# Splitting the probability-times-value matmuls of a fused attention kernel into three parts, and moving one normalisation and one exponential on ScalarE

## The chip, the cores and the metric

The kernel runs on one core of a Trainium2 chip. The metric is the device time of one execution in microseconds; the time of the kernel before is the median of three runs.

## The reference, cut to what matters

Eight sequences of 1024 rows of 256 numbers go through one pre-norm layer: windowed attention with 16 heads of 16 numbers, then a second product with the signs of a weight matrix.

```python
q = (x @ Wq.T + bq).reshape(B, S, N_HEADS, D_K)       # k and v alike
scores = jnp.einsum('bqhd,bkhd->bhqk', q, k) * SCALE
mask = (j <= i) & (j >= i - 128)
scores = jnp.where(mask, scores, -10000.0)
attn = jax.nn.softmax(scores, axis=-1) + 1e-09
ctx = jnp.einsum('bhqk,bkhd->bqhd', attn, v).reshape(B, S, D_MODEL)
y = ctx @ Wo.T + bo
# around it
x = x + attention(_layernorm(x))
x = x + einsum('bsi,oi->bso', _layernorm(x), sign(weight))
```

## The kernel before, in words

The 8 x 1024 rows are 64 tiles of 128 rows, eight to a sequence; two neighbouring tiles are a pair. The kernel is a software pipeline of slots, one for each tile, plus four at the end. Each engine has its own function `slot(b, t)`, an order written out by hand; the engines meet only by semaphores. In the slot of tile (b, t) the kernel does work for several tiles, each at its own stage (`parts`, from L200): the scores and exponentials of tile t itself, the row maxima of tile t+3 (`mx`), the transpose of the maxima of tile t+2 (`nm`), the product of probabilities with values of tile t-1 (`pv`), the output projection of tile t-3 (`op`) and the second layer of tile t-4 (`ff`). What is done by pairs alternates. An **even slot** (t = 0, 2, 4, 6) has the k projection of a pair (`k`) and the first layer norm of the pair six tiles on (`ln`); an **odd slot** has that pair's transpose (`t1`, L844) and the q and v projections (`tqv`).

TensorE's slot has eight `scores(b, t, f)`, f = 0 to 7, two matmuls each, which alternate between two banks of PSUM: fill f may start when the exponential f-2 has read its bank, so fill 1 of a slot waits for exponential 7 of the slot before. Between them stand the other parts. Before the change the order is: scores 0, maxima part 0 (`max_scores`), scores 1, transpose of the maxima (`turn_max`, L936), transpose of u (`turn_u`, L986), scores 2, then t1 or the first half of k, transpose of x (L1015), scores 3, the second half of k, maxima part 1, scores 4, transpose of the context (`turn_c`, L998), second layer, the first half of q, scores 5, the second half of q, maxima part 2, **the whole of `prob_v` (L976)**, scores 6, output projection, the first half of v, scores 7, the second half of v. In the slot t = 2 a sum of v (L1045) stands between scores 5 and maxima part 2; in the slot t = 3 a projection of the bias (`bias_proj`) stands behind scores 3, and it waits for the DVE's `cx` of that slot.

Maxima part i waits until the DVE has reduced part i-1 (`nmax`, L681), and part 0 and `turn_max` both wait for the reduction of part 2 of the slot before. `prob_v` runs four groups of heads; each head is one matmul for each key tile, with 32 columns of `v_ones` as weights and 128 columns of probabilities, 64 matmuls in all (32 in the slot t = 1, whose tile has one key tile alone). It waits until GpSimd has masked both halves of the probabilities (`mask_probs`, heads 0 to 7 and 8 to 15) and until ScalarE has copied the previous result out of its bank (`u`, L600).

ScalarE's slot has the eight exponentials (L542, L544 in a sequence's last tile) and between them the copies and splits that it shares with the DVE. Around the change the order is: exponential 0, exponential 1, copy of the maxima (`nmax_part`, L552), exponential 2; and later exponential 5, `q_part` (odd slots), `norm1` (even slots, two instructions, L479), exponential 6, the copy `u`, exponential 7, `v_part` (odd slots).

Of the kernel before, what the change touches and what calls it, by code (L numbers as in the profile page):

```python
# [40 lines left out]

MX_GROUPS = ((0, 1, 2), (3, 4, 5), (6, 7))
MXG = len(MX_GROUPS)


def build(nc, x, wq_t, wk_t, wv_t, wo_t, wf_t, bq_c, bk_c, bv_c, bo_r, out):
# [7 lines left out]
    with ExitStack() as ctx:  # L54
# [119 lines left out]
        prob_masked = sem("prob_masked")  # L174
# [3 lines left out]
        pv_filled, u_done = map(sem, ("pv_filled", "u_done"))  # L178
# [7 lines left out]
        def wait(eng, s, n):  # L186

            if n > 0:
                eng.wait_ge(s, n)
# [45 lines left out]
        def _(sp):  # L235
# [21 lines left out]
            def set_k_max(b, p):  # L257
                i, _ = halves(p)
                g = PAIRS * b + p

                wait(sp, mx_filled, MXG * (TILES * (b - 1) + min(2 * p + 3, TILES)))
                sp.wait_ge(k_16_done, g + 1)
# [199 lines left out]
        def _(act):  # L462
# [28 lines left out]
            def q_part(b, p, bank=gc):  # L491
                g = PAIRS * b + p
                act.wait_ge(q_filled, g + 1)

                if g > 0:
                    act.wait_ge(q_stacked[(g - 1) % 2], 96 * ((g - 1) // 2 + 1))
                for c in range(C):
                    last = a.activation(q_hi[:, c, :], bank[:, 2 * P * c:2 * P * (c + 1)], ACT.Identity, bias=bq[:, c:c + 1])  # L498
                last.then_inc(q_hi_done, 1)
# [30 lines left out]
            def exp(b, t, f):  # L530
                n = TILES * b + t
                act.wait_ge(sc_filled, SC_FILLS * n + f + 1)
                if f == 0:

                    wait(act, pv_filled, n - 1)
                    if n == 0:
                        act.wait_ge(w_lo_done, 4)
                        act.wait_ge(w_sign_done, 2)
                own, nxt = n % 2, 2 + n % 3
                sc = sc_bank[f % 2].rearrange("p (h s q) -> p s h q", h=2, s=2)  # L540
                if t < TILES - 1:
                    a.activation(prob[:, own:nxt + 1:nxt - own, 2 * f:2 * f + 2, :], sc, ACT.Exp, scale=SCALE).then_inc(exp_done, 1)  # L542
                else:
                    a.activation(prob[:, own, 2 * f:2 * f + 2, :], sc[:, 0], ACT.Exp, scale=SCALE).then_inc(exp_done, 1)  # L544
# [9 lines left out]
            def slot(b, t):  # L554
                now, part = parts(b, t)
                if now:
                    exp(b, t, 0)
                    exp(b, t, 1)
                if part["nm"]:
                    nmax_part(*part["nm"])  # L560
                if now:
                    exp(b, t, 2)
                if part["tqv"]:
                    xt_part(*part["tqv"])
                if part["ff"]:
                    bb, tt = part["ff"]
                    n = TILES * bb + tt
                    act.wait_ge(t2_filled, n + 1)

                    wait(act, ff_filled, n)  # L570
                    a.activation(t2_hi[:, :, :], gb[:, 0:D].rearrange("p (c q) -> p c q", c=C), ACT.Copy).then_inc(t2_hi_done, 1)
                if now:
                    exp(b, t, 3)
                if part["k"]:
                    k_part(*part["k"])
                    k_16_part(*part["k"])
                if now:
                    exp(b, t, 4)
                if part["op"]:
                    bb, tt = part["op"]  # L580
                    n = TILES * bb + tt
                    act.wait_ge(ct_filled, n + 1)

                    wait(act, op_filled, n)
                    a.activation(ct_hi[:, :, :], gb[:, 0:D].rearrange("p (c q) -> p c q", c=C), ACT.Copy).then_inc(ct_hi_done, 1)
                if now:
                    exp(b, t, 5)
                if part["tqv"]:
                    q_part(*part["tqv"])
                if part["ln"]:  # L590
                    norm1(*part["ln"])
                if now:
                    exp(b, t, 6)
                if part["pv"]:
                    bb, tt = part["pv"]
                    n = TILES * bb + tt
                    act.wait_ge(pv_filled, n + 1)

                    wait(act, ut_filled, n - 1)
                    a.activation(u[:, tt % 2, :], pv_bank[:, :], ACT.Copy).then_inc(u_done, 1)  # L600
                if now:
                    exp(b, t, 7)
                if part["tqv"]:
                    v_part(*part["tqv"])
# [27 lines left out]
        def _(dve):  # L632
# [40 lines left out]
            def row_max(b, t, i, banks=mx_banks):  # L673

                n = TILES * b + t
                h0, m = MX_GROUPS[i][0], len(MX_GROUPS[i])
                dve.wait_ge(mx_filled, MXG * n + i + 1)
                if i == 0:
# [133 lines left out]
            for t in range(3):  # L812
                for i in range(MXG):
                    row_max(0, t, i, (mx_banks, sc_banks)[(MXG * t + i) % 2])
                if t == 1:
# [6 lines left out]
        def _(pe):  # L822
# [74 lines left out]
            def max_scores(b, t, i, turns=(mx_banks,)):  # L897
# [7 lines left out]

                wait(pe, mx_done, MXG * n + i + 1 - len(turns))
                banks = turns[(MXG * n + i) % len(turns)]
                m = len(heads)
# [21 lines left out]
            def turn_max(b, t):  # L930
                n = TILES * b + t
                pe.wait_ge(mx_done, MXG * (n + 1))

                wait(pe, ct_lo_done, n - 5)
                wait(pe, nm_done, n)
                nc.tensor.transpose(gb[0:H, 0:P], nmax[:, n % 2, :], ident[:, :]).then_inc(nm_filled, 1)  # L936
# [25 lines left out]
                              q_stack[:, h % HB, P * t:P * t + q], start=True, stop=True)  # L962
                last.then_inc(sc_filled, 1)

            def prob_v(b, t):

                n = TILES * b + t
                pe.wait_ge(prob_masked, 2 * n + 2)

                wait(pe, u_done, n)  # L970
                terms = [(t - 1, 2 + (n - 1) % 3), (t, n % 2)][0 if t > 0 else 1:]
                for cg in range(4):
                    for k, (tile, part) in enumerate(terms):
                        for j in range(4):
                            h = 4 * cg + j
                            last = mm(pv_bank[32 * j:32 * (j + 1), P * cg:P * (cg + 1)], v_ones[:, tile, h, :], prob[:, part, h, :],  # L976
                                      start=cg == 0 and k == 0, stop=cg == 3 and k == len(terms) - 1, skip_group_check=True)
                last.then_inc(pv_filled, 1)

            def turn_u(b, t):  # L980
                n = TILES * b + t
# [81 lines left out]
            def slot(b, t):  # L1063
                now, part = parts(b, t)
                op, ff, tqv, k, mx, pv = (part[n] for n in ("op", "ff", "tqv", "k", "mx", "pv"))
                if now:
                    scores(b, t, 0)
                if mx:
                    max_scores(*mx, 0)
                if now:  # L1070
                    scores(b, t, 1)
                if part["nm"]:
                    turn_max(*part["nm"])
                if op:
                    turn_u(*op)
                if now:
                    scores(b, t, 2)
                if tqv:
                    t1(*tqv)
                if k:  # L1080
                    k_proj(*k, 0)
                if ff:
                    turn_x2(*ff, part["nm"])
                if now:
                    scores(b, t, 3)
                if now and t == 3:
                    bias_proj(b)
                if k:
                    k_proj(*k, 1)
                if mx:  # L1090
                    max_scores(*mx, 1)
                if now:
                    scores(b, t, 4)
                if now and t == 3:

                    pe.wait_ge(brow_done, b + 1)
                if op:
                    turn_c(*op)
                if ff:
                    second_layer(*ff, op)  # L1100
                if tqv:
                    q_proj(*tqv, 0)
                if now:
                    scores(b, t, 5)
                if tqv:
                    q_proj(*tqv, 1)
                if now and t == 2:
                    sum_bias(b)
                if mx:
                    max_scores(*mx, 2)  # L1110
                if pv:
                    prob_v(*pv)
                if now:
                    scores(b, t, 6)
                if op:
                    out_proj(*op)
                if now and (b, t) == (0, 0):
                    sum_signs()
                if tqv:
                    v_proj(*tqv, 0)  # L1120
                if now:
                    scores(b, t, 7)
                if tqv:
                    v_proj(*tqv, 1)
# [75 lines left out]
```

## Time and profile before

| | before |
|---|---|
| median of three runs | 773.72 us (770.41 to 773.73) |
| profiled execution, its own time | 773.72 us |
| span of the profiled execution | 771.9 us |
| TensorE matmul busy | 679.3 us, 88% of the span |
| ScalarE busy | 494.2 us, 64% |
| DVE busy | 487.8 us, 63% |
| GpSimd busy | 457.4 us, 59% |
| granted TensorE clock, mean | 0.979 |
| chain of work that ended last | PE 67%, DVE 13%, issue 6%, ACT 5% |

The busy times are sums over the span; the chain of waits is followed back from the last instruction and says which engine set the end at each step. PE is TensorE's matmuls, PEld its weight loads, DVE is VectorE, ACT is ScalarE, POOL is GpSimd.

### The profile page before, as it was taken

How to read it: one execution, taken by the hardware profiler on the slowest of the kernel's cores; microseconds unless marked ns; L12 is line 12 of the kernel's file. 1: busy time of each engine (PE TensorE's matmuls, PEld its weight loads, DVE VectorE, ACT ScalarE, POOL GpSimd, SP SyncE). 2: the span in 40 equal slices, each digit the busy share in tenths (PEclk: the TensorE clock that was granted, in tenths of full speed). 3: DMA queues.
4: the chain of work that ended last, by engine and by line, in shares of the span. 5: the costliest groups of instructions: out<-in, count | busy, mean ns of one | idle time of the engine just before them, and what ended most of it. 6: DMA issues, size and time to landing. Idle time of an engine off the chain costs nothing.

```text
span 771.9 us, 31430 instructions
## 1 busy us (share of the span) xinstructions
PE 679.3 (88%) x13076; PEld 597.0 (77%) x13076; DVE 487.8 (63%) x1044; ACT 494.2 (64%) x1061; POOL 457.4 (59%) x649
## 2 busy tenths in 40 slices
PE   3578999999999999999999999999999989999985
PEld 3456887888888888888877888888888878787773
DVE  4564656676766666667666757666666676676544
ACT  4246656776767676676667767676766766676651
POOL 7825546655655576466556647555764665566561
PEclk9889999999999999999999999999999999999997
DMA  3977657666766675586587657766665776676411
GB/s 117 110 98 107 107 97 125 109 116 106 126 120 118 105 116 113 110 124 119 106 113 127 114 88 126 122 120 101 118 113 113 119 120 117 112 108 112 78 35 35
DMA packets 94940, 83.73 MB, mean 108 GB/s; under 512 B 10416, under 2 KB 94800, under 8 KB 94800
## 3 DMA queue, kind: packets, MB, share of 16 engines
q1 hardware_dynamic: 93440, 80.42, 62.5%
q8 instruction: 104, 1.70, 1.2%
q10 hardware_dynamic: 1360, 1.31, 0.5%
q14 instruction: 36, 0.29, 0.2%
HBM read 18.22 MB, written 8.39 MB: 34 GB/s over the span
## 4 chain that ended last, share of the span: by engine, by line
PE 67%; DVE 13%; issue 6%; ACT 5%; DMA 1%; SPq 1%; DVEq 0%; ACTq 0%
PE gc L829 16%; PE pv L976 15%; PE sc L961 14%; PE ga L829 8%; DVE nmax L681 4%; PE mx L918 3%; DVE k_lo L669 3%; PE ga L986 3%; PE mx L924 3%; DVE xt_lo L654 2%; ACT k_hi L509 2%; PE gb L998 2%; ACT xt_hi L489 2%; DVE t_lo L730 1%; PE gb L1015 1%
## 5 line engine op out<-in xcount | busy, mean ns | idle before, releaser
L542 ACT ACTIVATE prob<-sc 128x512 f32<-128x512 f32 x448 | 263.5, 598 | 159.7 <-PE sc L961 155.3
L961 PE MATMUL sc<-q_stack,k_stack 128*128 128x256 f32 (+1 forms) x1024 | 228.2, 310 | 4.8 <-ACT prob L542 1.7
L681 DVE TENSOR_REDUCE nmax<-mx 128x6 f32<-128x960 f32 x188 | 195.1, 1038 | 44.6 <-PE mx L924 36.7
L961 PEld LDWEIGHTS sc<-q_stack,k_stack 128*128 128x128 f32 x1024 | 154.9, 190 | 37.8 <-issue 13.6
L428 POOL TENSOR_SCALAR ve<-mv 128x1 f32<-128x1 f32 x64 | 14.1, 221 | 260.7 <-DVE mv L773 260.7
L415 POOL TENSOR_SCALAR_AFFINE_SELECT prob<-prob 128x1024 f32<-128x1024 f32 x128 | 139.7, 1092 | 0.0
L412 POOL TENSOR_SCALAR_AFFINE_SELECT prob<-prob 128x1024 f32<-128x1024 f32 x112 | 122.4, 1093 | 13.7 <-ACT prob L542 13.6
L976 PE MATMUL pv<-prob,v_ones 128*32 128x128 f32 x3840 | 119.7, 277 | 0.0
L976 PEld LDWEIGHTS pv<-prob,v_ones 128*32 128x32 f32 x3840 | 102.4, 111 | 8.4
L762 DVE TENSOR_TENSOR x<-ga,xr 128x256 f32<-128x256 f32 x64 | 27.2, 425 | 94.3 <-PE ga L829 94.3
L918 PE MATMUL mx<-edges,ident 32*32 32x192 bf16 (+1 forms) x1320 | 44.1, 244 | 30.5 <-DVE nmax L681 29.0
L924 PE MATMUL mx<-k_max,q_stack 16*32 16x160 bf16 x4008 | 70.2, 229 | 0.6 <-issue 0.6
L661 DVE SCALAR_TENSOR_TENSOR q_lo<-gc,bq,q_hi 128x256 fp32r<-128x256 f32 x64 | 28.0, 479 | 54.2 <-ACT q_hi L498 54.2
L918 PEld LDWEIGHTS mx<-edges,ident 32*32 32x32 bf16 x1320 | 18.4, 88 | 54.0 <-DVE nmax L681 35.3
L404 POOL TENSOR_TENSOR vsum<-vsum,v_ones 128x256 f32<-128x256 f32 x56 | 41.1, 734 | 15.3 <-ACT v_ones L527 12.7
L423 POOL TENSOR_TENSOR xr<-xr,brow 128x256 f32<-128x256 f32 x64 | 46.7, 730 | 0.0
L924 PEld LDWEIGHTS mx<-k_max,q_stack 16*32 16x32 bf16 x4008 | 43.7, 91 | 2.1 <-issue 0.8
L544 ACT ACTIVATE prob<-sc 128x256 f32<-128x256 f32 x64 | 24.8, 387 | 30.6 <-PE sc L961 30.4
L669 DVE SCALAR_TENSOR_TENSOR k_lo<-gc,bk,k_hi 128x256 fp32r<-128x256 f32 x60 | 26.3, 480 | 28.0 <-ACT k_hi L509 28.0
L986 PE MATMUL ga<-ident,u 128*128 128x128 f32 x256 | 38.5, 273 | 1.7 <-DVE x L762 1.7
L998 PE MATMUL gb<-ident,cx 128*128 128x128 f32 x128 | 25.1, 278 | 16.1 <-DVE t_lo L730 16.1
L600 ACT ACTIVATE u<-pv 128x512 f32<-128x512 f32 x64 | 38.0, 593 | 2.0 <-PE pv L976 2.0
(141 smaller groups left out, 1419.4 us busy)
## 6 DMA issues: line engine op xcount, KB each, us to landing
q_stack<-q_hi SPq DMA_DIRECT2D x128, 128.0 KB, 4.2
k_stack<-k_hi SPq DMA_DIRECT2D x128, 128.0 KB, 4.5
xs<-x SPq DMA_DIRECT2D x32, 256.0 KB, 4.5
q_stack<-q_lo SPq DMA_DIRECT2D x64, 128.0 KB, 4.6
k_stack<-k_lo SPq DMA_DIRECT2D x64, 128.0 KB, 4.5
xr<-x SPq DMA_DIRECT2D x64, 128.0 KB, 2.0
out<-x SPq DMA_DIRECT2D x64, 128.0 KB, 3.4
k_max<-k SPq DMA_DIRECT2D x64, 64.0 KB, 2.8
```

The lines of the kernel that those rows point to most:

```text
L412: g.affine_select(out=nxt, in_=nxt, compare_op=ALU.is_ge, fill=0.0, base=0, pattern=[[0, HB], [-1, P]], channel_multiplier=1)
L415: g.affine_select(out=own, in_=own, compare_op=ALU.is_ge, fill=0.0, base=0, pattern=[[0, HB], [1, P]], channel_multiplier=-1).then_inc(pro ...
L423: g.tensor_tensor(xr[:, i], xr[:, i], brow[:, :], ALU.add).then_inc(xb_done, 1)
L542: a.activation(prob[:, own:nxt + 1:nxt - own, 2 * f:2 * f + 2, :], sc, ACT.Exp, scale=SCALE).then_inc(exp_done, 1)
L669: last = v.scalar_tensor_tensor(k_lo[:, g % 2, c, :], bank[:, 2 * P * c:2 * P * (c + 1)], bk[:, c:c + 1], k_hi[:, g % 2, c, :].bitcast(F32 ...
L681: v.tensor_reduce(nmax[:, n % 2, :].rearrange("p (r h) -> p r h", r=C)[:, :, h0:h0 + m], banks[:, :, 0:WIN * m].rearrange("p r (h k) -> p ...
L829: last = mm(dst, l, r, start=j == 0, stop=j == len(terms) - 1)
L918: mm(dst, ident16[rows, rows], mask.unsqueeze(1).broadcast_to(list(dst.shape)), start=True, stop=False, skip_group_check=True)
L924: last = mm(banks[QB * blk:QB * (blk + 1), rg, WIN * j:WIN * (j + 1)], q_16[64 * rg:64 * rg + DK, h, at:at + QB], k_max[64 * rg:64 * rg + ...
L961: last = mm(sc_bank[f % 2][:, 2 * P * j:2 * P * j + q], k_stack[:, h, ak:ak + P], q_stack[:, h % HB, P * t:P * t + q], start=True, stop=True)
L976: last = mm(pv_bank[32 * j:32 * (j + 1), P * cg:P * (cg + 1)], v_ones[:, tile, h, :], prob[:, part, h, :], start=cg == 0 and k == 0, stop= ...
L986: last = nc.tensor.transpose(ga[:, P * cg:P * (cg + 1)], u[:, t % 2, P * cg:P * (cg + 1)], ident[:, :])
```

## The change

`prob_v` gets a part number. Part 0 (head group 0) stands behind maxima part 0, part 1 (head group 1) behind maxima part 1, part 2 (groups 2 and 3) where the whole stood. Part 0 waits for the first half of the masked probabilities and for `u`, part 2 for the second half, and only part 2 signals the end. At the head of TensorE's slot, `turn_max` and scores 1 now stand ahead of maxima part 0. On ScalarE, exponential 1 moves behind the copy of the maxima, and `norm1` moves behind exponential 6.

```diff
+PV_GROUPS = ((0,), (1,), (2, 3))
...
@@ ScalarE's slot @@
                 if now:
                     exp(b, t, 0)
-                    exp(b, t, 1)
                 if part["nm"]:
                     nmax_part(*part["nm"])
                 if now:
+                    exp(b, t, 1)
                     exp(b, t, 2)
...
                 if part["tqv"]:
                     q_part(*part["tqv"])
+                if now:
+                    exp(b, t, 6)
                 if part["ln"]:
                     norm1(*part["ln"])
-                if now:
-                    exp(b, t, 6)
...
@@ TensorE @@
-            def prob_v(b, t):
+            def prob_v(b, t, i):
                 n = TILES * b + t
-                pe.wait_ge(prob_masked, 2 * n + 2)
-                wait(pe, u_done, n)
+                if i == 0:
+                    pe.wait_ge(prob_masked, 2 * n + 1)
+                    wait(pe, u_done, n)
+                if i == 2:
+                    pe.wait_ge(prob_masked, 2 * n + 2)
-                for cg in range(4):
+                for cg in PV_GROUPS[i]:
...
-                last.then_inc(pv_filled, 1)
+                if i == 2:
+                    last.then_inc(pv_filled, 1)
...
                 if now:
                     scores(b, t, 0)
+                if part["nm"]:
+                    turn_max(*part["nm"])
+                if now:
+                    scores(b, t, 1)
                 if mx:
                     max_scores(*mx, 0)
-                if now:
-                    scores(b, t, 1)
-                if part["nm"]:
-                    turn_max(*part["nm"])
+                if pv:
+                    prob_v(*pv, 0)
...
                 if mx:
                     max_scores(*mx, 1)
+                if pv:
+                    prob_v(*pv, 1)
...
                     max_scores(*mx, 2)
                 if pv:
-                    prob_v(*pv)
+                    prob_v(*pv, 2)
```

## Rows read from the trace of the kernel before

**Rows 1.** Waits of all engines: engine, line, releaser: us in total, times, longest.

```profile
PE mx L918 <- DVE nmax L681: 33.6, 32, 4.5
...
PE gb L998 <- DVE t_lo L730: 16.1, 27, 1.0
...
PE ga L829 <- DVE cx L694: 7.6, 7, 1.4
...
PE sc L961 <- ACT prob L542: 1.7, 4, 0.5
```

**Rows 2.** Chain that ended last, in order of time: start, us, what (even slot from 383.0).

```profile
387.33 0.48 ACT k_hi L509
387.83 0.88 DVE k_lo L669 x2
...
389.82 0.25 PE mx L918 x8
...
393.06 0.47 ACT u L600
393.54 0.61 ACT prob L542
394.20 0.44 PE sc L961 x2
...
416.89 0.11 PE gb L936
```

**Rows 3.** Timeline of TensorE, even slot up to 415.9, odd slot behind it.

```profile
405.53 0.28 PE L918 MATMUL mx<-edges,ident 32*32 32x192 bf16 x8
405.94 0.50 PE L961 MATMUL sc<-q_stack,k_stack 128*128 128x256 f32 x2
...
412.02 0.25 PE L918 MATMUL mx<-edges,ident 32*32 32x128 bf16 x8 [1.13 <-DVE nmax L681]
412.34 1.95 PE L976 MATMUL pv<-prob,v_ones 128*32 128x128 f32 x64
414.22 0.50 PE L961 MATMUL sc<-q_stack,k_stack 128*128 128x256 f32 x2
...
416.39 0.50 PE L961 MATMUL sc<-q_stack,k_stack 128*128 128x256 f32 x2
...
417.52 0.60 PE L844 MATMUL gc<-ident,xn 128*128 128x128 f32 x4
...
420.01 0.41 PE L998 MATMUL gb<-ident,cx 128*128 128x128 f32 x2 [0.58 <-DVE t_lo L730]
...
422.82 1.08 PE L976 MATMUL pv<-prob,v_ones 128*32 128x128 f32 x32
423.83 0.50 PE L961 MATMUL sc<-q_stack,k_stack 128*128 128x256 f32 x2
```

**Rows 4.** Timeline of ScalarE around the same end of an even slot.

```profile
411.77 1.09 ACT L479 ACTIVATE xn<-xs,nmr,rs 128x256 f32<-128x256 f32 x2
414.76 0.60 ACT L542 ACTIVATE prob<-sc 128x512 f32<-128x512 f32 x1 [1.89 <-PE sc L961]
415.26 0.59 ACT L600 ACTIVATE u<-pv 128x512 f32<-128x512 f32 x1
```

**Rows 5.** Timeline of TensorE, slots t = 2 and t = 3.

```profile
433.36 0.25 PE L918 MATMUL mx<-edges,ident 32*32 32x128 bf16 x8 [0.29 <-DVE nmax L681]
...
437.73 0.50 PE L961 MATMUL sc<-q_stack,k_stack 128*128 128x256 f32 x2
...
439.43 0.48 PE L961 MATMUL sc<-q_stack,k_stack 128*128 128x256 f32 x2
...
441.27 0.47 PE L829 MATMUL ga<-wh_o,cb_hi 128*128 128x256 f32 x2 [1.35 <-DVE cx L694]
```

**Rows 6.** Timeline of all engines, TensorE's weight loads behind the probability product.

```profile
392.03 0.30 PEld L961 LDWEIGHTS sc<-q_stack,k_stack 128*128 128x128 f32 x2 [0.20 <-issue]
```

**Rows 7.** Busy time by stretch: stretch, length, busy (x) PE, PEld, DVE, ACT, POOL, clock, DMA, GB/s.

```profile
441.00:448.00 7.00, 6.73 (x116) 6.23 (x120) 3.60 (x8) 2.31 (x5) 3.92 (x5) 0.76 0.88 120
```

More of the change, by code:

```diff
@@ L963, in scores @@
                 last.then_inc(sc_filled, 1)
-            def prob_v(b, t):
+            def prob_v(b, t, i):
                 n = TILES * b + t
-                pe.wait_ge(prob_masked, 2 * n + 2)
-                wait(pe, u_done, n)
-                terms = [(t - 1, 2 + (n - 1) % 3), (t, n % 2)][0 if t > 0 else 1:]
-                for cg in range(4):
+                if i == 0:
[4 more added lines that the diff above has]
+                for cg in PV_GROUPS[i]:
+                    terms = [(t - 1, 2 + (n - 1) % 3), (t, n % 2)][0 if t > 0 else 1:]
                     for k, (tile, part) in enumerate(terms):
```

## The prediction

> **What bounds the kernel now.** I read the shares of busy time first: TensorE is busy for 88% of the span, no other engine for more than 64%. So the kernel is TensorE's stream of work plus the holes in it. The list of waits then names the holes in the steady part [rows 1]: 33.6 us over 32 waits of the maxima matmuls for the DVE's `nmax`, 16.1 us over 27 waits of the context's transpose for `t_lo`, 7.6 us over seven waits for `cx`. The chain of waits shows what sets each. In an even slot it leaves TensorE when the k projection ends, goes through `k_hi`, `k_lo` and the reduction of part 1, and comes back at maxima part 2 [rows 2]: 2.5 us of ScalarE and DVE, which TensorE covers only in part, since there is no q projection in this slot; 1.13 us are idle [rows 3], 0.29 us in the slot t = 2, which has a sum of v there [rows 5]. In an odd slot the chain leaves at `t1` and comes back at the context's transpose 2.49 us later (417.52 to 420.01), with 0.58 us idle [rows 3]. There is a third crossing that hardly shows among the waits, and the change touches it: at the end of an even slot the chain runs from scores 6 over exponential 6, `u` and exponential 7 on ScalarE to scores 1 of the next slot, which starts 0.05 us after exponential 7 ends (393.54 + 0.61, 394.20) [rows 2]. TensorE is busy meanwhile with the output projection, scores 7, scores 0 and the maxima, so it looks covered, but it has no room: scores 6 to scores 1 takes 2.17 us (414.22 to 416.39) [rows 3].
>
> **The price of a part.** 64 matmuls take 1.88 us from their start to that of the next work (412.34 to 414.22), 32 take 1.01 us (422.82 to 423.83) [rows 3]. The difference, 0.87 us for 32, is 27 ns a matmul, and 0.14 us are left that come once for each stretch. So a quarter (16) costs 0.57 us, the half (32) 1.01 us, and the three parts 2.15 us where the whole cost 1.88: 0.27 us more in a slot. In the slot t = 1 the quarter has 8 matmuls (0.36 us) and the last part 16 (0.57). This is an extrapolation, bounded by no fixed cost (a quarter 0.47, a half 0.94) and by 0.20 us, the idle time of the weight loads behind the product [rows 6] (a quarter 0.63, a half 1.07). I take 0.14, as it comes from two lengths of the same work.
>
> The Trainium skill bears on this in "TensorEngine Tiling (Array Packing)", section "Tiling Modes": changing the tiling mode drains TensorE, while changing the tile within a mode does not. These matmuls use 32 columns of weights and stand between full-size ones, so each new part is two more changes of mode instead of none, and the fixed 0.14 us would be such drains. By the 128 cycles that "TensorE: Matmul & The Clock Gate" (section "Step-by-step: what each phase is for") gives for a drain, an estimate is 0.05 us for each part, and the sum would come near 778 us instead; the row is three times that price.
>
> **Even slot, up to scores 6.** Ahead of the k projection stands one thing more, part 0; the other moves at the slot's head only change order. The k projection therefore ends 0.57 us later, and the chain over `k_hi`, `k_lo`, `nmax` to maxima part 2 with it: +0.57. Part 1 (0.57) stands inside that hole and is hidden in it, leaving about 0.56 us of the 1.13 idle. Behind maxima part 2 there are 1.01 us instead of 1.88: scores 6 comes at +0.57 - 0.87 = -0.30. So far the change gains. In the slot t = 2 the hole is 0.29 us only, part 1 does not fit, and scores 6 comes at about -0.17.
>
> **The end of the even slot.** ScalarE is in order, and behind exponential 6 it now has `norm1`: two instructions, 1.09 us as a group [rows 4]. Successive instructions there start 0.47 to 0.50 us apart though each lasts 0.60 (414.76, 415.26; `u` to exponential 7 in rows 2), so `norm1` adds 2 x 0.49 = 0.98 us ahead of `u` and exponential 7. Where it stood it was free: it ended at 412.86 and exponential 6 came at 414.76, after 1.89 us of waiting for scores 6 [rows 4]. Where it goes it lies on the third crossing, and scores 6 to scores 1 grows from 2.17 to 3.15 us. TensorE has about 1.7 us of work for it, so some 1.3 us become idle. Queued behind scores 1 on TensorE are maxima part 0, part 0 of the product and all that follows, so nothing fills it. Scores 1 of the odd slot: -0.30 + 0.98 = +0.68 (t = 3: +0.81).
>
> **Odd slot.** From scores 1 to `t1` TensorE now has also maxima part 0 (0.41 us, 405.53 to 405.94 [rows 3]) and part 0 (0.57), and no longer the transpose of the maxima (0.11 [rows 2]): +0.87. From `t1` to the context's transpose the chain over `xt_hi`, `xt_lo`, `t_lo` stays 2.49 us; part 1 goes into its 0.58 us hole. Then -0.87 from the shorter last part. The pair of slots ends at 0.68 + 0.87 - 0.87 = **+0.68 us**. With t = 1: 0.68 + 0.66 - 0.44 = **+0.90**. The pair t = 2, 3 is another case: `bias_proj` waits 1.35 us for `cx` there [rows 5], which hangs on the DVE, not on scores 1. Scores 3 comes 1.70 us behind scores 1 now (437.73 to 439.43) and would 2.57 behind it, that is at 438.54 + 2.57 = 441.11; `bias_proj` starts near 441.45 instead of 441.27, +0.18. Part 1 then adds 0.57 in the open and the last part takes 0.87 off: **-0.12**.
>
> **What costs nothing.** Exponential 1 behind the copy of the maxima: the transpose comes earlier by a maxima part, and scores 3, which waits for exponential 1, comes more than 1.5 us after scores 1 [rows 5]. The new wait of part 0 for the first mask: GpSimd makes it in the slot before, behind exponential 3. DVE: its first reduction moves by less than TensorE does. In the odd slots v waits for `q_lo`, and the shorter last part brings v 0.87 us nearer; I count that covered, and if it is not, it takes back the same few tenths.
>
> **Sum.** `norm1` is in the even slots of seven sequences and in the first of the eighth, 29 times. 8 x 0.90 + 14 x 0.68 + 7 x (-0.12) = 7.2 + 9.5 - 0.8 = 15.9 us. The last three pairs have no `norm1` and no new pairs to load; a few tenths of hole are filled in each, -1 us. With +14.9 us less a little for the cold first slots, I take +14: the profiled execution's own time is 773.72 us, the same as the median, so **788 us** (+1.8%). With no fixed cost the same sum gives 8 x 0.58 + 14 x 0.34 + 7 x (-0.6) - 1 = +4, 778 us; with 0.20 us it gives 8 x 1.14 + 14 x 0.92 + 7 x 0.2 - 1 = +22, 796 us.
>
> **Rivals.** A change is taken as no change within 0.5%, 3.9 us, 769.9 to 777.6 us.
> *A, faster: the holes are filled and `norm1` stays covered.* It needs scores 1 of the odd slot to be released by TensorE's own order and not by exponential 7. Then 0.98 us goes off 29 pairs, 788 - 28 = 760 us. For it: that crossing shows hardly any idle time of TensorE. Against it: exponential 7 ends 0.05 us ahead of scores 1. It decides from the point where TensorE's work between scores 6 and scores 1 is over 3.1 us; I find 1.7. Something between, with holes filled better than I see, would still be below 770.
> *B: a part costs in proportion to its matmuls.* 778 us. For it: the maxima parts change the form of the matmuls seven times a slot already. Against it: the two lengths, and the weight loads' 0.20 us.
> *C: the split has no effect to be measured,* since what fills the holes and what `norm1` opens are equal: about 1.0 us (0.57 and most of 0.58) less and 0.98 more in a pair, if also the order at the slot's head is free: 774 us. Against it: the 0.27 us of each slot.
> *D: the split costs more than its 0.14 us,* by the weight loads' 0.20 us, by v waiting for `q_lo`, or by the clock. The granted clock was 0.76 on average from 441 to 448 us [rows 7], just where the 1.35 us hole of t = 3 is, and such a stretch costs about 7 x 0.24 = 1.7 us; one or two more such stretches can follow the longer holes. 797 us.
>
> **Chances.** Forecast (782 to 793 us) 0.50, A 0.13, B 0.14, C 0.10, D 0.13. B lies across the bound and gives 0.05 to no change, the rest to slower; C gives 0.08 to no change and 0.02 to slower. Slower: 0.50 + 0.13 + 0.09 + 0.02 = 0.74; same 0.13; faster 0.13. The range takes in the bounds 778 and 796 and most of C: 773 to 797 us.
>
> **What would show it.** In the changed kernel's trace: ScalarE's `norm1` between exponential 6 and `u` in even slots, with `u` some 1.5 us behind exponential 6; waits of the score matmuls for `prob` up from 1.7 us [rows 1] to some 30 us or more over 29 slots; the wait of maxima part 2 for `nmax` down from 1.13 to about 0.56 us in even slots, that for `t_lo` down to few tenths, that for `cx` gone; the fixed price readable where 16 product matmuls are followed by the next work 0.57 us after their start. The forecast is wrong if scores 1 of odd slots starts well after exponential 7, or if the pairs are shorter than before.

## The result and the profile after

The changed kernel takes 806.97 us (median; 798.45 to 813.16) where the kernel before takes 772.07 us in the same session: a ratio of 1.042, with an interval from 1.033 to 1.051. It is 34 us slower; 14 were forecast, and the range ended at 797. One execution of the changed kernel in each of its two sessions (813.16 us at a clock of 0.941 here, 813.13 us at 0.946 in the run changed_again) counts as slow, being over 1.5% above its fastest: the ratios leave it out, and differences to the changed kernel are taken below from the other three executions, whose medians are 806.22 and 806.52 us. The profiled execution took 802.16 us (span 800.4) at a granted clock of 0.965, against 773.72 us and 0.979.

The waits of TensorE in the changed kernel (engine, line, releaser: us in total, times, longest):

```profile
PE sc L962 <- ACT prob L543: 38.4, 33, 1.4
...
PE mx L919 <- DVE nmax L682: 19.8, 25, 4.7
...
PE gb L1003 <- DVE t_lo L731: 3.6, 8, 1.0
```

Against [rows 1]: what the split was for has happened. The wait for `nmax` is down from 33.6 to 19.8 us, that for `t_lo` from 16.1 to 3.6, and that for `cx` is no longer among the longest. In their place scores wait 38.4 us for exponentials, where it was 1.7. TensorE's timeline from an even slot into an odd one shows where (start, us, engine, line, operation):

```profile
402.12 0.25 PE L919 MATMUL mx<-edges,ident 32*32 32x128 bf16 x8 [0.56 <-DVE nmax L682]
...
402.44 1.08 PE L980 MATMUL pv<-prob,v_ones 128*32 128x128 f32 x32
403.45 0.50 PE L962 MATMUL sc<-q_stack,k_stack 128*128 128x256 f32 x2
...
406.59 0.44 PE L962 MATMUL sc<-q_stack,k_stack 128*128 128x128 f32 x2 [1.40 <-ACT prob L543]
...
407.37 0.65 PE L980 MATMUL pv<-prob,v_ones 128*32 128x128 f32 x16
407.94 0.66 PE L991 MATMUL ga<-ident,u 128*128 128x128 f32 x4
```

Maxima part 2 waits 0.56 us instead of 1.13 [rows 3]. Scores 6 is at 403.45, scores 1 at 406.59: 3.14 us where it was 2.17, with 1.40 us idle (1.27 in the other pairs). The quarter of the product costs 0.57 us (407.37 to 407.94), the half 1.01 (402.44 to 403.45). ScalarE's timeline of the same place answers [rows 4]:

```profile
403.99 0.60 ACT L543 ACTIVATE prob<-sc 128x512 f32<-128x512 f32 x1 [1.79 <-PE sc L962]
404.49 1.08 ACT L480 ACTIVATE xn<-xs,nmr,rs 128x256 f32<-128x256 f32 x2
405.47 0.58 ACT L601 ACTIVATE u<-pv 128x512 f32<-128x512 f32 x1
405.94 0.59 ACT L543 ACTIVATE prob<-sc 128x512 f32<-128x512 f32 x1
```

`norm1` stands between exponential 6 and `u`, `u` starts 1.48 us behind exponential 6 instead of 0.50, exponential 7 ends at 406.53 and scores 1 starts 0.06 us later.

That much was in the sum. What was not is the clock. Busy time by stretch around one such hole (scores 1 at 241.32), columns as in [rows 7]:

```profile
238.00:241.00 3.00, 2.05 (x25) 1.57 (x13) 1.29 (x4) 2.27 (x5) 0.29 (x2) 1.00 0.17 55
241.00:242.00 1.00, 0.68 (x29) 0.54 (x34) 0.00 (x0) 1.00 (x4) 1.00 (x2) 1.00 0.68 195
242.00:246.00 4.00, 4.00 (x73) 3.32 (x57) 2.09 (x4) 1.94 (x5) 2.27 (x3) 0.57 0.83 144
246.00:249.00 3.00, 3.00 (x60) 2.67 (x45) 2.65 (x5) 1.60 (x4) 2.14 (x2) 1.00 0.63 136
```

The clock is full through the hole and at 0.57 on average just behind it, that is mostly at the lower of its two levels, 1.2 instead of 2.4 GHz, though TensorE is busy again all the time. Taken microsecond by microsecond, such stretches come 11 times behind the first 70 us of this execution and twice in the kernel before, one that lasts to the end of an execution not counted. All 11 begin within 3 us behind a hole ahead of scores 1.

**A measure without the clock.** Between `t1` of successive odd slots most intervals repeat within some 0.02 us, and a low stretch stands out by 1.3 to 1.9 us. The undisturbed intervals of a sequence of eight slots (t = 1 to 3, 3 to 5, 5 to 7, 7 to 1) are the direct effect alone. The last column counts stretches of low clock in the profiled execution, without the first 70 us and without one that lasts to its end (as in the kernel before from 764 us, in split_only from 748 us).

| kernel | intervals, us | sum | median, us | low |
|---|---|---|---|---|
| before | 21.33, 23.44, 22.15, 22.14 | 89.06 | 772.07 | 2 |
| changed | 22.63, 23.60, 22.94, 22.70 | 91.87 | 806.97 | 11 |
| norm_back | 21.66, 22.86, 21.97, 21.73 | 88.22 | 763.45 | 0 |
| norm_only | 22.31, 23.45, 23.12, 23.10 | 91.98 | 791.84 | 1 |
| scores1_late | 21.72, 22.80, 22.05, 21.83 | 88.40 | 764.65 | 1 |
| fill_hole | 22.63, 23.60, 22.94, 22.69 | 91.86 | 791.14 | 5 |
| fill_some | 22.62, 23.61, 22.94, 22.70 | 91.87 | 792.48 | 1 |
| split_only | 21.54, 22.98, 21.85, 21.62 | 87.99 | 763.92 | 0 |
| head_only | 21.75, 23.46, 22.56, 22.55 | 90.32 | 779.13 | 0 |
| two_parts | 20.36, 22.70, 20.78, 20.56 | 84.40 | 738.03 | 0 |
| two_parts_t3 | 20.36, 21.67, 20.78, 20.57 | 83.38 | 730.49 | 0 |

### The profile page after: what moved, and what is told of

The parts are those of the page before. It is cut to its first block, busy times and chain, and to the rows that moved or that the text cites. A ratio compares the mean times of both kernels' runs of the same rounds, so it can differ in the third digit from the quotient of the medians.

```text
span 800.4 us, 31430 instructions
## 1 busy us (share of the span) xinstructions
PE 707.4 (88%) x13076; PEld 596.4 (75%) x13076; DVE 494.1 (62%) x1044; ACT 493.4 (62%) x1061; POOL 459.0 (57%) x649
## 4 chain that ended last, share of the span: by engine, by line
PE 68%; ACT 9%; DVE 9%; issue 6%; DMA 1%; SPq 1%; ACTq 0%; DVEq 0%
PE gc L830 16%; PE sc L962 14%; PE pv L980 14%; PE ga L830 6%; PE ga L991 5%; PE mx L919 4%; DVE nmax L682 4%; PE mx L925 3%; DVE k_lo L670 3%; ACT xn L480 3%; ACT u L601 2%; ACT prob L543 2%; PE gc L845 2%; ACT k_hi L510 2%; PE gb L1020 2%
## 5 line engine op out<-in xcount | busy, mean ns | idle before, releaser
L962 PE MATMUL sc<-q_stack,k_stack 128*128 128x256 f32 (+1 forms) x1024 | 227.9, 314 | 40.6 <-ACT prob L543 38.4
L962 PEld LDWEIGHTS sc<-q_stack,k_stack 128*128 128x128 f32 x1024 | 158.9, 195 | 76.6 <-ACT prob L543 47.5
L980 PE MATMUL pv<-prob,v_ones 128*32 128x128 f32 x3840 | 147.0, 280 | 0.5 <-issue 0.4
L980 PEld LDWEIGHTS pv<-prob,v_ones 128*32 128x32 f32 x3840 | 94.2, 110 | 26.2 <-issue 1.5
L991 PE MATMUL ga<-ident,u 128*128 128x128 f32 x256 | 46.0, 307 | 1.2 <-DVE x L763 1.2
L991 PEld LDWEIGHTS ga<-ident,u 128*128 128x128 f32 x256 | 29.3, 150 | 14.8 <-issue 14.0
L431 POOL TENSOR_TENSOR rs<-ve,half 128x1 f32<-128x1 f32 x64 | 36.0, 562 | 5.3
```

The source lines that it names most:

```text
L962: last = mm(sc_bank[f % 2][:, 2 * P * j:2 * P * j + q], k_stack[:, h, ak:ak + P], q_stack[:, h % HB, P * t:P * t + q], start=True, stop=True)
L991: last = nc.tensor.transpose(ga[:, P * cg:P * (cg + 1)], u[:, t % 2, P * cg:P * (cg + 1)], ident[:, :])
```

## The experiments

The kernel before, run beside them, took 770.9 to 772.0 us (medians of the sessions).

**norm_back: the changed kernel without its move of `norm1`.**

```diff
                 if part["tqv"]:
                     q_part(*part["tqv"])
-                if now:
-                    exp(b, t, 6)
                 if part["ln"]:
                     norm1(*part["ln"])
+                if now:
+                    exp(b, t, 6)
```

> The changed kernel with norm1 back ahead of exponential 6; all else of the change stays. Theory P (norm1 on the crossing from an even slot to an odd one, with the TensorE clock falling in the hole it opens): the hole of 1.27 us before scores 1 goes, scores 6 to scores 1 is back at 2.17 us, an undisturbed sequence of eight slots falls from 91.87 us by 4 x 0.98 to about 88.0 us, and stretches of low clock fall from 11 to about 3; time 757 to 768 us, faster than before. Rival S (the split and the new order at the slot's head are the loss, norm1 is covered): 795 us or more.

Measured: 763.45 us, ratio 0.990 (0.988 to 0.991) to before. From TensorE's timeline of norm_back:

```profile
100.93 0.50 PE L962 MATMUL sc<-q_stack,k_stack 128*128 128x256 f32 x2
...
103.10 0.50 PE L962 MATMUL sc<-q_stack,k_stack 128*128 128x256 f32 x2 [0.30 <-ACT prob L543]
```

2.17 us again from scores 6 to scores 1, and 0.30 us idle. One moved pair of lines turns a gain of 7 us into a loss of 34. The rival that blamed the split and the order at the head asked for 795 us.

**norm_only: the kernel before with the same move alone.** Its diff is that of norm_back the other way round.

> The kernel before with only norm1 moved behind exponential 6. Theory P: scores 6 to scores 1 grows from 2.17 to 3.15 us in 29 slots, a hole of about 1.0 us (the maxima part still stands ahead of scores 1); 25 us of direct loss, since the slot t = 3 absorbs part of it in its wait for cx, and some stretches of low clock more: 795 to 810 us. Rival S: within 0.5% of before, 772 us.

Measured: 791.84 us, 1.026 (1.025 to 1.028). The wait in norm_only:

```profile
PE sc L961 <- ACT prob L542: 28.7, 32, 1.1
```

+2.92 us in a sequence, 21 us in all, less than the 25 expected: from t = 3 to 5 nothing is added (23.45 against 23.44), as the wait for `cx` swallows one of the four delays. And the clock stays up, which the expectation of 795 us or more had not allowed for. This kernel's sequence is as long as the changed kernel's (91.98 and 91.87 us) and yet it is 14 us faster; its holes ahead of scores 1 are 0.85 to 1.10 us long, since the maxima part still stands in them, not 1.27 to 1.40. Its one low stretch follows a wait of 1.13 us at maxima part 2.

**fill_hole: work put into the hole.** Nine matmuls whose product is not used, ahead of scores 1 in t = 1, 5 and 7.

```diff
+            def fill_hole(b, p):
+                pe.wait_ge(k_lo_done, PAIRS * b + p)
+                for _ in range(9):
+                    mm(gc[:, 0:D], w_hi["q"][:, 0, 0:P], w_hi["q"][:, 0, :], start=True, stop=True)
...
                 if part["nm"]:
                     turn_max(*part["nm"])
+                if now and tqv and t != 3:
+                    fill_hole(*tqv)
                 if now:
                     scores(b, t, 1)
```

> The changed kernel with nine extra matmuls of 256 columns ahead of scores 1 in the odd slots t = 1, 5 and 7; their product goes to a bank that is overwritten and is not used. They take 1.07 us of TensorE and fit into the 1.27 us hole, so no other instruction should move. Theory P, clock part (the clock falls because TensorE stands still there): scores 1 stays at 3.15 us behind scores 6, undisturbed sequences stay at 91.9 us, low stretches fall from 11 to about 3 and the time by about 8 x 1.4 = 11 us, to 790 to 797 us. Rival C (the low clock comes from something else, or by chance): as many low stretches as in the changed kernel, 800 to 810 us.

Measured: 791.14 us, 1.026 (1.023 to 1.029). From its timeline:

```profile
243.31 1.31 PE L1071 MATMUL gc<-wh_q 128*128 128x256 f32 x9
244.82 0.50 PE L962 MATMUL sc<-q_stack,k_stack 128*128 128x256 f32 x2 [0.21 <-ACT prob L543]
```

The intervals are those of the changed kernel to 0.01 us, so nothing else moved, and TensorE does more work; still it is 15 us faster. That is the price of the clock by itself. Of its five low stretches (two of them back to back) all but one follow a hole of t = 3, which was left open.

**changed_again and fill_some: the changed kernel once more, and with two such matmuls instead of nine** (`range(2)`).

> The changed kernel itself once more, beside a run of the same kernel with a little filling. Theory P: 8 to 14 stretches of low clock again, each beginning within 2 us behind a hole ahead of scores 1, and 798 to 813 us. If the stretches were chance of one session, it would come near 790 us, the time of the kernel with the filled hole.

> The changed kernel with two extra matmuls ahead of scores 1 in t = 1, 5 and 7 instead of nine (the product is not used): the hole shrinks from 1.27 to about 1.03 us, the size it has in the kernel with norm1 alone moved, which kept its clock. If the length of this one hole is what matters, few low stretches are left and the time is 788 to 796 us. If the other waits of the changed kernel, which this leaves alone, are what brings the clock down, it stays at 800 us or more.

Measured: 808.89 us (1.044, 1.037 to 1.051) for the changed kernel, whose executions were granted 0.946 to 0.964; its profiled one, at 813.13 us, had 16 low stretches, more than the 8 to 14 expected, each within 3 us behind a hole ahead of scores 1. 792.48 us (1.026, 1.021 to 1.031) for fill_some, at 0.969 to 0.986. From its timeline, in the slots t = 1 and 3:

```profile
150.52 0.51 PE L962 MATMUL sc<-q_stack,k_stack 128*128 128x256 f32 x2 [1.03 <-ACT prob L543]
...
172.93 0.51 PE L962 MATMUL sc<-q_stack,k_stack 128*128 128x256 f32 x2 [1.27 <-ACT prob L543]
```

A quarter of a microsecond less idle time in three of four holes gives 14 us back, about what nine matmuls gave, and leaves one low stretch. The changed kernel's other waits, which this leaves alone, are not enough to bring the clock down so often.

**scores1_late: `norm1` stays where the change puts it, scores 1 moves behind the work that waited for it.**

```diff
                 if part["nm"]:
                     turn_max(*part["nm"])
-                if now:
-                    scores(b, t, 1)
                 if mx:
                     max_scores(*mx, 0)
                 if pv:
                     prob_v(*pv, 0)
+                if now:
+                    scores(b, t, 1)
```

> The changed kernel, norm1 where the change puts it, but at the slot's head scores 1 stands behind maxima part 0 and part 0 of the product. Theory P: scores 1 of odd slots still starts 3.15 us after scores 6, but 0.98 us of TensorE's work (0.41 + 0.57) now lies in the hole, of which some 0.3 us are left; sequence about 88.0 to 88.5 us, low stretches back to about 3, time 758 to 770 us. What costs is then what is queued behind the waiting scores 1, not norm1's place alone. Rival S: no change against the changed kernel, 800 us or more.

Measured: 764.65 us, 0.992 (0.990 to 0.995): as good as with `norm1` back, to 0.18 us in a sequence. So a late exponential is no loss in itself. It is one when TensorE's work is queued behind it: 0.98 us of that work, put ahead of scores 1, fills the hole. What is left of the hole is the wait of part 0 for `u`, 0.46 us at 411.42 on its timeline.

**split_only and head_only: the other two parts of the change alone.** split_only puts part 0 behind the transpose of the maxima and leaves all orders as before; head_only has the change's order at the slot's head, on TensorE and for exponential 1, and the product whole.

> The kernel before with only the product split into its three parts; part 0 stands behind the transpose of the maxima, the order at the slot's head and on ScalarE is that of before. Theory P, with its parts at 0.57 and 1.01 us: a normal pair of slots changes by -0.30 (even slot) + 0.57 - 0.87 (odd slot) = -0.60 us, t = 0 and 1 by -0.38, t = 2 and 3 by -0.47; a sequence from 89.06 to 87.0 us, time 755 to 758 us. Rival S (the split is a loss, or worth no more than in the kernel with norm1 back, 88.2 us a sequence): 763 us or more.

> The kernel before with only the order at the slot's head changed: on TensorE transpose of the maxima and scores 1 ahead of maxima part 0, on ScalarE exponential 1 behind the copy of the maxima. Theory P: in odd slots scores 1 waits for exponential 7 in any case; before, the 0.41 us of maxima part 0 lay in that wait and the 0.11 us of the transpose behind it, now the other way round, so 0.30 us more in each odd slot but t = 3, where the wait for cx hides it: a sequence from 89.06 to about 90.0 us, time 777 to 779 us. Rival H (the order at the head is free or a gain): 768 to 772 us.

Measured: split_only 763.92 us (0.990, 0.987 to 0.992), a gain, but 6 us short of the expected range and inside the rival's 763 us or more: the split alone is worth no more than the kernel with `norm1` back. head_only took 779.13 us (1.010, 1.008 to 1.012), a loss as expected, +1.26 us in a sequence (0.94 were worked out). In its odd slots the way from scores 1 to `t1` is 1.58 us where it was 1.13 [rows 3], 0.45 more and not 0.30:

```profile
419.40 0.50 PE L961 MATMUL sc<-q_stack,k_stack 128*128 128x256 f32 x2 [0.30 <-ACT prob L542]
...
420.98 0.60 PE L844 MATMUL gc<-ident,xn 128*128 128x128 f32 x4
```

Scores to maxima part takes 0.44 us there (419.40 to 419.84), where scores to transpose took 0.34 in the kernel before (416.39 to 416.73), and the transposes of u up to the next scores 0.42 (420.25 to 420.67), where they took 0.36. Scores 3 never waits for exponential 1 in this trace, so exponential 1 behind the copy of the maxima is free, as forecast; the loss is TensorE's order. Where split_only fell short shows in its timeline, behind the transpose of the maxima in an even slot:

```profile
402.26 0.27 PE L936 MATMUL gb<-ident,nmax 128*16 128x128 f32 x1
...
402.46 0.64 PE L979 MATMUL pv<-prob,v_ones 128*32 128x128 f32 x16
403.03 0.66 PE L990 MATMUL ga<-ident,u 128*128 128x128 f32 x4
403.44 0.48 PE L961 MATMUL sc<-q_stack,k_stack 128*128 128x256 f32 x2
```

Transpose to product takes 0.20 us, where transpose to transpose took 0.11 [rows 2], and the transposes of u take 0.41 us up to the next scores. In the kernel before that was 0.36 (416.84 to 417.20 on its timeline). Together part 0 costs 0.57 + 0.15 = 0.72 us in this place: 0.09 us for entering from full-size matmuls, which the 0.57 us read behind a maxima part do not hold, and some 0.05 in the transposes behind, which head_only pays behind a maxima part too. 8 x 0.15 = 1.2 us is about the 1.0 us missed in a sequence. With the split in it, the order at the head costs only 0.23 us in a sequence (norm_back 88.22, split_only 87.99), which fits: it also puts part 0 behind a maxima part.

**two_parts and two_parts_t3: parts only where the holes are.** Both start from the kernel before, no order changed; the product is cut in two halves (`prob_v` is given the head groups that it runs), the first behind maxima part 1. In two_parts_t3 it stands ahead of `bias_proj` in the slot t = 3:

```diff
                 if now:
                     scores(b, t, 3)
+                if pv and t == 3:
+                    prob_v(*pv, (0, 1))
                 if now and t == 3:
                     bias_proj(b)
                 if k:
                     k_proj(*k, 1)
                 if mx:
                     max_scores(*mx, 1)
+                if pv and t != 3:
+                    prob_v(*pv, (0, 1))
...
                 if pv:
-                    prob_v(*pv)
+                    prob_v(*pv, (2, 3))
```

> The kernel before with the product in two halves, the first (groups 0 and 1) behind maxima part 1, the second where the whole stood; nothing ahead of the k projection and of t1, where the chains leave TensorE. Theory P (a part gains only where it stands inside a hole): in the even slot the half (1.01 us) fits the 1.13 us hole, -0.87; in the odd slot it exceeds the 0.7 us that are free there by 0.3, -0.6; t = 1 -0.44; t = 2 and 3 together about 0, as their hole for cx lies ahead of it. A sequence from 89.06 to about 84.8 us, time 738 to 744 us. Rival: what the halves leave free is taken by the next thing on the crossing, exponential 7 or q_lo, and it stays near 756 us like three parts.

> As the kernel with two halves, but in the slot t = 3 the first half stands behind scores 3, ahead of the projection of the bias, where TensorE waits 1.0 us for cx. Theory P: that hole takes it, a sequence about 1.0 us less than with two halves, 7 us in all: 731 to 737 us. Rival: the bias projection is then late by itself, since the DVE's cx is ready by the time of the half, and nothing is gained.

Measured: 738.03 us (0.957, 0.954 to 0.960) and 730.49 us (0.947, 0.944 to 0.950), the first at the lower end of its expected range, the second 0.5 us below, and both faster than either kernel of this case. The three waits of [rows 1] in two_parts:

```profile
PE mx L918 <- DVE nmax L681: 7.8, 4, 4.5
PE ga L829 <- DVE cx L694: 7.6, 7, 1.4
...
PE gb L1002 <- DVE t_lo L730: 2.0, 2, 1.0
```

What is left of the first and third belongs to the ends of the run; the second is the hole of t = 3, from its timeline:

```profile
166.92 0.47 PE L829 MATMUL ga<-wh_o,cb_hi 128*128 128x256 f32 x2 [1.01 <-DVE cx L694]
```

In two_parts_t3 the same matmul has no wait:

```profile
167.24 0.47 PE L829 MATMUL ga<-wh_o,cb_hi 128*128 128x256 f32 x2
```

and TensorE is busy for 94% of the span:

```profile
PE 682.4 (94%) x13076; PEld 591.2 (81%) x13076; DVE 490.0 (67%) x1044; ACT 499.0 (69%) x1061; POOL 457.5 (63%) x649
```

## Why the prediction was wrong

**The sign and the mechanism of the direct part held.** Scores 6 to scores 1 at 3.15 us: 3.14. Half of the 1.13 us hole left: 0.56. A quarter at 0.57 and a half at 1.01 us: measured so. The fixed 0.14 us for each stretch stood; rival B, which had none, is out. Rival A, that `norm1` stays covered, is refuted by norm_only and norm_back. Rival C, that gain and loss cancel, is out as well: the split alone gains 7 us, the move of `norm1` alone loses 21.

The Trainium skill, "TensorEngine Tiling (Array Packing)", section "Tiling Modes", has a drain at a change of mode. The traces show a fixed price that fits one, 0.14 us and up to 0.15 more by what stands around a part; no run separates a drain from other causes. It is not the 0.05 us estimated from the Trainium skill's "TensorE: Matmul & The Clock Gate", section "Step-by-step: what each phase is for". Two slips of the prediction lie here: parts 0 and 1 stand behind maxima parts of 32*32, not between full-size matmuls, and with 0.05 us for each part its own sum gives some 781 us, not 778.

**The step that failed: the sum was made at the kernel before's clock.** The prediction saw some 1.3 us become idle in each pair and priced the idle time alone. The clock stood only in rival D, as "one or two more such stretches", 3 us. It was nine more in the profiled execution, some 13 us at about 1.4 us each, and 14 us between medians (806.52 against 792.48 us, nearly the same schedule). Rival D had the right cause and a fifth of its size. The kernel before gave little warning: 21 of its slots have the 1.13 us wait at maxima part 2, with a low stretch behind one of them. The Trainium skill, "TensorE: Matmul & The Clock Gate", section "A second HAM failure mode: psum-queue depth-cycling", tells of a clock that goes up and down when TensorE idles briefly and often between groups of matmuls; this trace agrees, with 11 low stretches behind holes of 1.27 to 1.40 us.

**The direct part was too small as well.** Worked out: +2.14 us in a sequence; measured: +2.81, that is 4.7 us over seven sequences. By intervals the forecast was +1.24, -0.25, +0.68, +0.47, measured +1.30, +0.16, +0.79, +0.56. The second holds most of it: the wait for `cx` was taken as 1.35 us from the one slot shown [rows 5], while in the six others it is 1.00 to 1.11 (7.6 us over seven waits in [rows 1] said so), so there was less to swallow what came late. In the other three it is mainly the odd slot's +0.87 us from scores 1 to `t1`: in t = 3 that way grew from 1.13 us (437.73 to 438.86) to 2.15 (171.87 to 174.02 in the changed kernel), by 1.02, just as the order at the head cost 0.45 and not 0.30 us in head_only. Direct: 20.5 us by fill_some's median over that of before in its session (792.48 - 772.01), where the sum had 14.9; clock: 14.0 us (806.52 - 792.48). The 0.9 us of the direct part that the sequences leave over belong to the ends of the run and were not taken apart.

**A part of the change that was not weighed alone.** The order at the head was put into the odd slot's sum as +0.30 us; alone it adds 0.41 us to three of four intervals, and it was never weighed by itself: with the product whole it is a loss of 8 us (head_only). The three parts of the change, alone, are +1.26, +2.92 and -1.07 us in a sequence, +3.11 together; combined they are +2.81.

**Open.** Why the changed kernel's low stretches follow some of its 29 holes and not others, and why so small a change of their length settles it, was not tested further.

## What to carry to other kernels

Split work goes into holes, and a part placed ahead of the point where the chain leaves the engine fills none: two halves inside the holes gained 33 us, three parts with one at the slot's head 7 us. Before moving anything on a helper engine look at crossings that show no wait: where the consumer starts 0.05 us behind the producer there is no room, and a delay there is paid in full as long as all other work is queued behind the waiting instruction; putting some of that work ahead of it may cure this. When idle time of TensorE grows, price the clock too, and test it apart with a few matmuls of no use in the hole.

## What the runs showed of the hardware

TensorE's clock fell behind holes of little more than a microsecond: one of 1.27 to 1.40 us in each pair of slots went with 11 low stretches in one execution and 16 in another, one of 0.85 to 1.10 us with one (behind another wait, of 1.13 us), and 0.24 us of useless matmuls in most of the holes was worth 14 us of 807. In this kernel, matmuls on 32 columns of weights cost 0.14 us for each stretch of them beside their 27 ns each, and 0.15 us more where the neighbours on both sides are full-size transposes.
